# Forming the negated row maximum of the second softmax with a tensor-scalar instead of a reduction

## The edit

The constant second column of z_max, minus the logarithm of the scale, is gone together with its one memset, so z_max has half the size and is written without gaps. z_off is no longer a sum over two columns with its sign turned, but one multiplication by -1 and one addition of the logarithm, both in one tensor-scalar instruction. It reads 12 elements a partition in place of 24 and writes the same 12. Waits, order and engine stay.

```diff
-        z_max = sb("z_max", [128, 2, H1, 2])
+        z_max = sb("z_max", [128, 2, H1])
...
-            dve.memset(z_max[:, :, :, 1], -math.log(PSCALE))
...
-                    dve.tensor_reduce(z_max[:, g, :, 0], z[:, g, :].rearrange("p (a n) -> p a n", a=H1),
+                    dve.tensor_reduce(z_max[:, g, :], z[:, g, :].rearrange("p (a n) -> p a n", a=H1),
                                       AX.X, ALU.max).then_inc(z_maxed[g].sem, 1)
...
-                    dve.tensor_reduce(z_off[:, g, :], z_max[:, g, :, :], AX.X, ALU.add, negate=True)\
+                    dve.tensor_scalar(z_off[:, g, :], z_max[:, g, :], -1.0, math.log(PSCALE), ALU.mult, ALU.add)\
                         .then_inc(z_offset[g].sem, 1)
```

## The computation

```python
def _L1_gnn_ref(feat_in, adj, W, b, w_src, w_dst, H_w, H_b):
    h = jnp.einsum('bnd,ade->bane', feat_in, W)
    th = jnp.tanh(h)
    attn_src = jnp.einsum('bane,aeo->bano', th, w_src)
    attn_dst = jnp.einsum('bane,aeo->bano', th, w_dst)
    attn = attn_src + jnp.swapaxes(attn_dst, 2, 3)
    attn = jnp.where(attn >= 0, attn, LEAKY_ALPHA * attn)
    attn = jnp.where(mask, jnp.float32(-999.0), attn)
    attn = jax.nn.softmax(attn, axis=-1)
    feat_out = jnp.einsum('banm,bame->bane', attn, h) + b
...
```

## The kernel as it stood

| what | value |
|---|---|
| time, median of 3 | 1154.35 us (1153.71 to 1154.98) |
| time of the profiled execution | 1154.35 us |
| its span | 1152.5 us |
| PE busy | 1018.7 us, 88% |
| VectorE (DVE) busy | 979.4 us, 85% |
| ScalarE (ACT) busy | 953.4 us, 83% |
| GpSimd (POOL) busy | 793.8 us, 69% |
| from 300 to 900 us: PE, DVE, ACT, POOL busy | 570.38, 544.33, 537.70, 453.67 us of 600 |
| granted TensorE clock, 300 to 900 us | 0.98 |

### One profiled run, no edit

How to read it: one execution, slowest core, us unless ns; L and a number is a source line. 1 busy time by engine, 2 the same in 40 slices (tenths; PEclk the granted TensorE clock), 3 DMA queues, 4 the chain that set the end, 5 groups by cost and what they waited for, 6 DMA issues and landing times. The chain is left out here.

```text
span 1152.5 us, 32840 instructions
## 1 busy us (share of the span) xinstructions
PE 1018.7 (88%) x10570; PEld 849.5 (74%) x10570; DVE 979.4 (85%) x1969; ACT 953.4 (83%) x2251; POOL 793.8 (69%) x653
## 2 busy tenths in 40 slices
PE   4689999999999999999999999999999999997550
PEld 4687877877877778887777787787787787876420
DVE  4658899889899888899998898999898988989753
ACT  4447989899898888999898889998898889888563
POOL 1124777777777777777787777777777778777664
PEclk9689999999999999999999999999999999999875
DMA  5021556554455555544455555444555555445553
GB/s 196 15 54 47 117 136 137 129 130 121 107 120 133 125 143 121 135 116 113 114 134 125 143 121 142 113 117 123 121 125 138 128 135 126 105 114 116 108 104 89
DMA packets 315187, 136.50 MB, mean 118 GB/s; under 512 B 268944, under 2 KB 310160, under 8 KB 315152
## 3 DMA queue, kind: packets, MB, share of 16 engines
q1 hardware_dynamic: 315152, 136.06, 49.2%
HBM read 30.56 MB, written 12.58 MB: 37 GB/s over the span
## 5 line engine op out<-in xcount | busy, mean ns | idle before, releaser
L1394 POOL TENSOR_TENSOR p_lo<-z,p_hi 128x1536 f16<-128x1536 f32 x64 | 199.2, 3112 | 80.1 <-ACT p_hi L845 80.1
L837 ACT ACTIVATE z<-z,z_off 128x128 f32<-128x128 f32 x768 | 231.5, 399 | 2.6 <-DVE z_off L1191 2.6
L1399 POOL TENSOR_TENSOR f<-f,x_kept 128x384 f32<-128x384 f32 x64 | 69.4, 1084 | 146.8 <-DVE f L1217 143.0
L810 ACT ACTIVATE p<-p,p_off 128x128 f32<-128x128 f32 x384 | 119.1, 389 | 24.8 <-DVE p_off L1114 24.5
L1350 POOL TENSOR_TENSOR prod<-th,w_sd_rows 128x768 f32<-128x768 f32 x64 | 118.2, 1848 | 17.7 <-ACT th L758 14.8
L664 PE MATMUL gen<-h_part,p1t_hi 128*128 128x33 f16 x1536 | 67.8, 180 | 62.8 <-DMA p1t_lo<-p_lo 62.7
L500 PE MATMUL gen<-W_hi,x1t 128*128 128x384 f16 x384 | 105.8, 331 | 16.7 <-DMA x1t<-x_part 16.7
L664 PEld LDWEIGHTS gen<-h_part,p1t_hi 128*128 128x128 f16 x1536 | 64.0, 97 | 72.6 <-DMA p1t_lo<-p_lo 38.1
L1178 DVE SCALAR_TENSOR_TENSOR z<-zp,z 128x1536 f32<-128x1536 f32 x64 | 111.9, 1749 | 2.9 <-ACT z L819 1.8
L1185 DVE TENSOR_REDUCE z_max<-z 128x12 f32<-128x1536 f32 x64 | 111.5, 1742 | 0.1
L500 PE MATMUL gen<-Hw_hi,x1t 128*128 128x384 f16 x384 | 105.2, 329 | 0.0
(11 more groups left out here) (170 smaller groups left out, 3865.7 us busy)
## 6 DMA issues: line engine op xcount, KB each, us to landing
xt_raw<-x_t SPq DMA_DIRECT2D x32, 384.0 KB, 3.7
x_raw<-x SPq DMA_DIRECT2D x32, 384.0 KB, 3.2
x_held<-x SPq DMA_DIRECT2D x64, 192.0 KB, 2.2
x_kept<-x_held SPq DMA_DIRECT2D x64, 192.0 KB, 2.5
out<-out_tile SPq DMA_DIRECT2D x64, 192.0 KB, 1.9
mask_kept<-mask SPq DMA_DIRECT2D x32, 64.0 KB, 1.8
mask<-mask_kept SPq DMA_DIRECT2D x32, 64.0 KB, 1.9
adj<-adj SPq DMA_DIRECT2D x32, 32.0 KB, 2.7
```

The source lines that it names most:

```text
L810: last = act.activation(p0[:, g, N * h:N * (h + 1)], p0[:, g, N * h:N * (h + 1)], ACT.Exp, bias=p0_off[:, g, h:h + 1])
L837: last = act.activation(z[:, g, N * h:N * (h + 1)], z[:, g, N * h:N * (h + 1)], ACT.Exp, bias=z_off[:, g, h:h + 1])
L1394: pool.tensor_tensor(p1_lo[:, g, :], z[:, g, :], p1_hi[:, g, :], ALU.subtract).then_inc(w1_lo[g].sem, 1)
L1399: pool.tensor_tensor(f[:, g, :], f[:, g, :], x1_kept[:, g, :], ALU.subtract).then_inc(f_diff[g].sem, 1)
```

## Measured

Change in run time: +3.4%.

The kernel after the change took 1193.6 us (median of 4 runs, 1191.83 to 1195.29), against 1154.56 us before; the ratio is 1.0339 (95% interval 1.0321 to 1.0357), 39 us more. The profiled execution took 1194.23 us, its span is 1192.4 us.

The account below looks back on a forecast made before the run. A tight ring of z_off, ScalarE's exponentials, GpSimd's p1_lo, a transpose and TensorE was taken to bound each turn. About 1 us net over some 30 turns, 30 us in all, gave 1184 us, range 1155 to 1230.

Parts of the forecast that it names:

- The direct cost: z_off itself: 160 ns now, a tensor-scalar of two elements 169 ns, so the direct sum is within 1 us.
- a tensor-scalar waits for GpSimd's running instruction: VectorE's tensor-scalar between SBUF tiles waits until GpSimd's running operation ends (559 ns against 169 ns); the reduction does not.
- A wait of 2.7 us: z_off of graph 1, behind p1_lo's start, would end 2.7 us later, holding up ScalarE's exponentials and VectorE's q and k remainders.
- the escape: In some turns z_off starts just ahead of p1_lo; if turns settle so, 1154 us; chance within 0.2%: 0.15.
- About 1 us net a turn, 30 us in all: Idle gaps (about 1.5 us of TensorE per 33 us turn) hide part of the wait; about 1 us net over some 30 turns.
- z_off of graph 0 loses 0.3 to 0.5 us: Under GpSimd operations of 1 us, mostly off the path; far more if it finds no gap between back-to-back operations.
- all other engines were busy about 90%: In the steady turns TensorE is busy 570 of 600 us and the other engines about 90%, so a turn is a tight ring.

## Afterwards

### Why the prediction was right

**Main cause.** The change cost 39 us (1154.56 to 1193.6 us) because z_off of graph 1, now a tensor-scalar between two SBUF tiles, waits until the GpSimd instruction that is running (p1_lo, 3.11 us) has ended: 2.85 us in place of 0.16 us, once a turn, while ScalarE's exponentials (2.16 us in the turn looked at) and TensorE's next product (2.35 us, for a remainder of k that VectorE makes just behind z_off) wait behind it. That instruction alone changed, in the old layout, took the kernel to 1192.0 us. The same instruction 0.8 us earlier, where GpSimd is idle, took 0.16 us. With GpSimd's instruction cut in halves it took 1.40 us, ending with the first half, and the kernel took 1156.9 us.

**The direct cost was put at under 1 us: right.** The shortest tensor-scalar takes 160 ns, the reduction took 160 ns in the median.

**That a tensor-scalar waits for GpSimd's running instruction and a reduction doesn't, was read from one small tensor-scalar that took 169 ns at one line and 559 ns at another: right.** The measurements named above show it by the place (0.16 us where GpSimd is idle), by the length of GpSimd's instruction (1.40 us behind a half) and by the kind of VectorE's (a reduction at the same place, 0.15 us). The Trainium skill, "SBUF — State Buffer", section "Who interferes with whom", says that a tensor-scalar in one of VectorE's two-port modes and a GpSimd instruction exclude each other for a whole instruction, and that a reduction on trn2 does not contend. The traces agree on both: 2.85 us against 0.16 us at the same place, though in which mode the instruction ran no trace shows. The same section says that whichever starts first has the way. The traces agree: in the changed kernel z_off took 2.85 us where it started 0.29 us behind p1_lo, and 0.17 us in the one turn, near the end, where it started 0.11 us ahead.

**A wait of 2.7 us, in some turns escaped: the size right, the escape not.** Before, z_off of graph 1 started 0.02 to 0.05 us ahead of p1_lo in 11 of the 27 turns from 181 to 1035 us, within 0.06 us behind it in two, and 0.2 to 0.3 us behind in the rest. After, it started behind in all 27. It isn't the wait of graph 0 that closed the escape: with the tensor-scalar on graph 1 alone no turn escaped either, and with it on graph 0 alone 17 of 27 turns had graph 1 ahead of p1_lo. What the traces show is ScalarE's copy of the logits out of PSUM, some 7 us ahead of z_off; here in one turn before and one after:

```profile
568.37 1.45 ACT L819 ACTIVATE z<-zp 128x1536 f32<-128x1536 f32 x1 [0.27 <-PE zp L651]
```
```profile
585.33 1.46 ACT L819 ACTIVATE z<-zp 128x1536 f32<-128x1536 f32 x1
```

In the 13 turns before in which z_off started ahead of p1_lo or within 0.06 us of it, and in no other of the 27, ScalarE had stood 0.27 us for TensorE's logits at this copy, and p1_lo came later for it. In none of the 27 turns after did it stand there. A reading that fits is that the wait keeps itself up, as ScalarE, held back by z_off, comes to the copy when the logits are there already; no run isolated this.

**About 1 us net a turn, 30 us in all: the net of the wait sized right, the whole low by a quarter.** The idle gaps of TensorE were to hide a part of the 2.7 us. From the second to the twenty-ninth z_off of graph 1 the 27 turns took 886.8 us before and 922.5 us after, 1.32 us a turn. Here are two neighbouring turns before, then two after (us, busy us of PE, PEld, DVE, ACT, POOL, granted TensorE clock, DMA share, GB/s):

```profile
673.77:706.14 32.37, 30.87 (x334) 25.77 (x333) 29.57 (x61) 29.53 (x72) 25.00 (x21) 1.00 0.52 127
706.14:739.36 33.22, 31.41 (x330) 26.46 (x329) 29.78 (x61) 29.24 (x71) 24.44 (x20) 0.95 0.52 124
```
```profile
557.70:592.84 35.14, 32.33 (x331) 26.35 (x331) 31.97 (x61) 29.29 (x71) 24.66 (x21) 0.95 0.46 117
592.84:626.39 33.55, 30.72 (x331) 25.55 (x331) 32.00 (x62) 29.21 (x72) 24.73 (x21) 1.00 0.49 123
```

The shorter turns, each at a granted clock of 1.00, grew from 32.42 us (mean of 14) to 33.53 us (mean of 16), the 1.1 us that is left of the wait where idle gaps have hidden the rest. The longer turns, each with a mean granted clock of 0.95 in both kernels, grew from 33.30 us (13 turns) to 35.10 us (11 turns). Before the change a longer turn cost 0.9 us over a shorter one, after it 1.6 us. So 16 × 1.11 + 11 × 1.80 us make 37.6 us, less 1.8 us because two turns moved from the longer to the shorter kind: 35.8 us, of 39.9 us in the span. Of the 35.8 us, 27 × 1.11 us make 30 us, the forecast's figure, and 5.8 us come from the longer turns. Of what lies outside these turns, 3.5 us came in the turn right behind them, 33.63 us before and 37.09 us after. In both kernels the clock of a longer turn fell behind idle time of TensorE; first a turn before, then one after:

```profile
712.77:715.77 3.00, 1.44 (x21) 1.14 (x20) 2.44 (x5) 2.87 (x5) 2.40 (x3) 1.00 1.11 240
715.77:718.77 3.00, 3.00 (x43) 3.00 (x44) 1.82 (x5) 1.27 (x4) 1.97 (x2) 0.54 0.87 192
```
```profile
557.70:561.00 3.30, 1.32 (x33) 1.04 (x31) 3.30 (x4) 1.15 (x4) 3.30 (x2) 1.00 0.57 199
561.00:564.00 3.00, 2.65 (x10) 1.32 (x10) 2.96 (x8) 3.00 (x11) 1.26 (x1) 0.58 0.87 162
```

Before, TensorE was busy 1.44 of 3 us as it stood for the transpose of p1_lo, and had a mean clock of 0.54 in the 3 us behind it. After, it was busy 1.32 of 3.30 us as it stood for the remainder of k, and had a mean clock of 0.58 in the 3 us behind it. Part of each later stretch was run at 1.2 GHz. So the slow stretch is not new, and its depth is the same (0.95 over the turn). What has changed is where it begins; TensorE's first products behind the wait, before and then after:

```profile
715.74 0.21 PE L664 MATMUL gen<-h_part,p1t_hi 128*128 128x33 f16 x2 [1.56 <-DMA p1t_lo<-p_lo]
```
```profile
561.35 0.44 PE L500 MATMUL gen<-W_hi,x1t 128*128 128x384 f16 x1 [2.33 <-DVE k_lo L982]
```

Before, it begins over products of 33 columns, and TensorE was busy 0.76 us longer in a longer turn than in a shorter one (means of 31.61 and 30.85 us). After, it begins over products of 384 columns, and that became 1.48 us (32.25 and 30.77 us). This part of the loss, 11 × 0.69 us, was not forecast and was not isolated by a run of its own. The kernel with p1_lo in halves fits it: its longest wait of TensorE was 0.9 us, its clock stayed at 1.00, and it had no longer turns.

**That z_off of graph 0 loses 0.3 to 0.5 us, mostly off the path, and far more should it find no gap between back-to-back GpSimd instructions: off the path was right.** It goes in at the end of the GpSimd instruction that runs and takes 0.39 us, so it loses 0.2 us, less than forecast. Alone it costs nothing clear of the noise (1155.58 us against 1154.47 us).

**That all other engines were busy about 90% in the steady turns was misread for one of them.** VectorE and ScalarE were (544.33 and 537.70 of 600 us), GpSimd was busy 453.67 us, 76%. The forecast did not rest on it, but it is this idle time of GpSimd in which a tensor-scalar can be placed at no cost.

**The layout was not seen as a cost.** The change also took 96 bytes a partition out ahead of p1_hi, p1_lo and all later tiles. With the reduction kept and only this done, the kernel took 1166.7 us against 1154.5 us. An unused tile of 96 bytes, with the tensor-scalar moved out of GpSimd's way, took it from 1164.5 to 1155.3 us, and the landing time of the transpose of p1_hi from 3.2 back to 3.7 us. So the shorter landing of p1_hi goes with the longer kernel. A chain that fits: the load of the next x, issued between two transposes, and the transpose of p1_lo of graph 0 behind it then collide more. From 300 to 900 us that transpose lands after 4.5 us in the mean before, 5.0 us with the addresses moved, and 4.5 us again with the unused tile, and TensorE waits 23.4, 26.8 and 23.6 us for it. Of the 27 turns, 18 were of the longer kind at a clock of 0.95 with the reduction kept and the addresses moved, against 13 before. That the addresses are the cause is shown; that the two transfers collide is argued. The Trainium skill, "DMA: Bandwidth & Descriptors", section "How a descriptor splits into AXI transactions", says that a descriptor that doesn't start at a multiple of 256 bytes costs extra beats (transfers of 32 bytes). A shift by 96 bytes changes where descriptors start, so this may be what lies behind 3.7 and 3.2 us, but no run here read addresses or single descriptors, and it is not shown. In the changed kernel this cost hardly shows (1193.6 against 1192.0 us with the old layout and the wait on graph 1 alone), and there TensorE has no wait for that transpose from 300 to 900 us.

### What to carry to other kernels

Choose VectorE's instruction by what GpSimd does at that moment and not by its element count: here a tensor-scalar of 12 fp32 elements a partition from SBUF to SBUF took the rest of GpSimd's running instruction on top (2.85 us), and a reduction went straight in (0.16 us). If it must be a tensor-scalar, put it where GpSimd is idle, or cut GpSimd's long instruction, since the wait ended at the first boundary (1.40 us). Ask also what TensorE does right behind a wait: a slow stretch of its clock cost 0.9 us a turn where it began over short products and 1.6 us where it began over long ones, though no run isolated this. When a buffer changes its size, keep the later tiles' addresses, with a pad if need be, so that a comparison sees one change and not two.

### What was not expected of the hardware

- The address of the SBUF tiles behind a DMA transpose matters: 96 bytes a partition moved its landing from 3.7 to 3.2 us, and the time by 9 to 12 us the other way, in kernels where TensorE waits for a transpose.
- VectorE gets in between two GpSimd instructions that stand back to back (586.59 against a next start of 586.50 in the records).
- Cutting GpSimd's instruction in two cost it 0.14 us (3.11 to 3.25 us) and gave back 37 of the 39 us, more than the 15 to 30 us expected before the run: nearly every turn took 33.04 to 33.13 us, against 33.53 and 35.10 us in the changed kernel, and the granted clock stayed at 1.00.
